# Two transformer layers on eight cores: layer 1's values and router scores from one product, its padded buffers filled by GpSimd during layer 0

## The edit

The router's weights and layer 1's value weights stand side by side in one tile of 136 columns (WVRH and WVRL), and one product of three passes for each tile of tokens gives both, into banks 4 and 5 (VR). ScalarE copies the scores from there to LR ahead of the last root, and copies the values of two tiles ahead of the router's exponential, those of the other two behind the features. Seven filler matmuls, not two, follow the product. GpSimd clears V1, SPLIT and PN's padding in layer 0, ahead of the broadcast of the last inverse, once the tensors that share their place are done with.

```diff
@@ -37,7 +37,7 @@
 DEN_EPS = 1e-05
 WARM_START = 14
 WARM_WEIGHTS = 5
-WARM_FEATURES = 2
+WARM_FEATURES = 7
 WARM_ROUTER = 4
 WARM_SCORES = 2
 WARM_GROUP = 6
@@ -101,11 +101,9 @@
         X1 = sb("X1", [P, TILES, D])
         XH2 = sb("XH2", [P, S], F32R)
         XL2 = sb("XL2", [P, S], F32R)
-        RTH = sb("RTH", [P, E], F32R)
-        RTL = sb("RTL", [P, E], F32R)
         WVO1 = sb("WVO1", [P, 2, P])
-        WV1H = sb("WV1H", [P, P], F32R)
-        WV1L = sb("WV1L", [P, P], F32R)
+        WVRH = sb("WVRH", [P, P + E], F32R)
+        WVRL = sb("WVRL", [P, P + E], F32R)
         WQKH = sb("WQKH", [P, 2 * FB, P], F32R)
         WQKL = sb("WQKL", [P, 2 * FB, P], F32R)
         W1F = sb("W1F", [P, E, HID])
...
@@ -144,7 +142,7 @@
 
             @block.gpsimd
             def _(pool):
-                gpsimd0(pool)
+                gpsimd0(pool, clear_values, clear_features)
                 gpsimd1(pool)
 
             @block.tensor
...
@@ -344,10 +342,13 @@
             chain(nc.gpsimd.tensor_scalar(WQKH[:], WQK[:], 1.0, 1.0, ALU.mult, ALU.mult))
             nc.gpsimd.tensor_tensor(WQKL[:], WQK[:], WQKH[:].bitcast(F32), ALU.subtract).then_inc(weights_split, 1)
             pool.wait_ge(vo1_copied, 1)
-            nc.gpsimd.tensor_scalar(WV1H[:], WVR[:, 0:P], 1.0, 1.0, ALU.mult, ALU.mult)
-            chain(nc.gpsimd.tensor_scalar(RTH[:], WVR[:, P:P + E], 1.0, 1.0, ALU.mult, ALU.mult))
-            nc.gpsimd.tensor_tensor(WV1L[:], WVR[:, 0:P], WV1H[:].bitcast(F32), ALU.subtract)
-            nc.gpsimd.tensor_tensor(RTL[:], WVR[:, P:P + E], RTH[:].bitcast(F32), ALU.subtract).then_inc(weights_split, 1)
+            chain(nc.gpsimd.tensor_scalar(WVRH[:], WVR[:], 1.0, 1.0, ALU.mult, ALU.mult))
+            nc.gpsimd.tensor_tensor(WVRL[:], WVR[:], WVRH[:].bitcast(F32), ALU.subtract).then_inc(weights_split, 1)
+            pool.wait_ge(q_split, PAIRS)
+            pool.wait_ge(o_scaled, 1)
+            clear_values(pool)
+            pool.wait_ge(s_ready, UNITS)
+            clear_features(pool)
             pool.wait_ge(inv_ready, PAIRS)
             sums = RINV[:, 0:2 * TILES].rearrange("p (s t) -> p t s", t=TILES)
             nc.gpsimd.tensor_scalar(RB[:], sums.unsqueeze(3).broadcast_to([P, TILES, 2, DH]), 1.0, 1.0, ALU.mult,
...
@@ -895,6 +896,7 @@
         YT = sb("YT", [P, S])
         RD = sb("RD", [P, TILES, HPG])
         LG = sb("LG", [P, TILES, E])
+        LR = sb("LR", [P, TILES, E])
         LX = sb("LX", [P, TILES])
         SPLIT = sb("SPLIT", [P, 2, 2, SLOT])
         VAR = sb("VAR", [P, TILES, 2 * H1])
@@ -908,6 +910,7 @@
         OVER = sb("OVER", [E, S])
         FREE = sb("FREE", [P, E])
         RANK = sb("RANK", [P, TILES, E])
+        VR = PS[:, 4:6, :].rearrange("p b (h c) -> p (b h) c", c=2 * P)
         KEPT = PS[:, 5, P:P + TILES * E].rearrange("p (t e) -> p t e", e=E)
         PLACE = PS[:, 5, P + TILES * E:P + 2 * TILES * E].rearrange("p (t e) -> p t e", e=E)
         PLACES = sb("PLACES", [E, S])
...
@@ -983,11 +986,11 @@
             def turn_features(u):
 
                 if u == 0:
-                    pe.wait_ge(cleared, 1)
+                    pe.wait_ge(cleared, 4)
                 if u % 2 == 0:
                     pe.wait_ge(pj_normed, u // 2 + 1)
                 if u == 2:
-                    pe.wait_ge(v_copied, 1)
+                    pe.wait_ge(v_copied, TILES)
                 elif u > 2:
                     pe.wait_ge(feats_out, u)
                 for t in range(TILES):
@@ -1143,17 +1146,14 @@
                                             start=(k == 0), stop=(k == 2))
                 last.then_inc(pj_ready, 1)
             for t in range(TILES):
-                for k, (xs, w) in enumerate(((XH2, RTH), (XH2, RTL), (XL2, RTH))):
-                    last = nc.tensor.matmul(PS[:, 4, t * E:(t + 1) * E], xs[:, cols(t)], w[:], start=(k == 0), stop=(k == 2))
-            last.then_inc(logits, 1)
-            for t in range(TILES):
-                for k, (xs, w) in enumerate(((XL2, WV1H), (XH2, WV1H), (XH2, WV1L))):
-                    last = nc.tensor.matmul(PS[:, 5, cols(t)], xs[:, cols(t)], w[:], start=(k == 0), stop=(k == 2))
-            last.then_inc(v_ready, 1)
+                for k, (xs, w) in enumerate(((XL2, WVRH), (XH2, WVRH), (XH2, WVRL))):
+                    last = nc.tensor.matmul(VR[:, t, 0:P + E], xs[:, cols(t)], w[:], start=(k == 0), stop=(k == 2))
+            last.then_inc(vr_ready, 1)
             keep_busy(nc, PS, WQKH[:, 0, :], WQKH[:].rearrange("p f n -> p (f n)"), WARM_FEATURES, 6)
             turn_features(0)
             turn_features(1)
             pe.wait_ge(shifted, 1)
+            pe.wait_ge(v_copied, 2)
             keep_busy(nc, PS, WQKH[:, 0, :], WQKH[:].rearrange("p f n -> p (f n)"), WARM_ROUTER, 4)
             pe.wait_ge(sc_ready, 1)
             for m in range(2):
@@ -1292,24 +1292,29 @@
                 nc.scalar.activation(VAR[:, t, :], VAR[:, t, :], ACT.Sqrt, bias=EPS[:, t:t + 1],
                                      scale=1.0 / FEAT).then_inc(std_ready, 1)
 
+            def copy_values(t):
+                nc.scalar.activation(V1[:, t, :, 0:HD], VR[:, t, 0:P].rearrange("p (h d) -> p h d", d=HD), ACT.Copy,
+                                     scale=RSTD2[:, t:t + 1]).then_inc(v_copied, 1)
+
             for t in range(TILES):
                 if t >= 2:
                     root_of_variance(t - 2)
                 square_projected(t)
             root_of_variance(TILES - 2)
+            act.wait_ge(vr_ready, 1)
+            nc.scalar.activation(LR[:], VR[:, :, P:P + E], ACT.Copy).then_inc(logits, 1)
             root_of_variance(TILES - 1)
             nc.scalar.activation(WARM[:, 4:5], WARM[:, 0:1], ACT.Exp)
+            act.wait_ge(cleared, 4)
+            act.wait_ge(rstd2_ready, 1)
+            for t in range(2):
+                copy_values(t)
             act.wait_ge(shifted, 1)
             nc.scalar.activation(LG[:], LG[:], ACT.Exp).then_inc(expd, 1)
             features(0)
             features(1)
-            act.wait_ge(v_ready, 1)
-            act.wait_ge(cleared, 3)
-            act.wait_ge(rstd2_ready, 1)
-            for t in range(TILES):
-                last = nc.scalar.activation(V1[:, t, :, 0:HD], PS[:, 5, cols(t)].rearrange("p (h d) -> p h d", d=HD),
-                                            ACT.Copy, scale=RSTD2[:, t:t + 1])
-            last.then_inc(v_copied, 1)
+            for t in range(2, TILES):
+                copy_values(t)
             for k in range(UNITS1):
                 g, i = divmod(k, PER_GROUP)
                 square(k)
@@ -1461,7 +1466,7 @@
                 dve.wait_ge(std_ready, 2 * half + 2)
                 return nc.vector.reciprocal(VAR[:, two, :], VAR[:, two, :])
 
-            lg = PS[:, 4, 0:TILES * E].rearrange("p (t e) -> p t e", e=E)
+            lg = LR[:]
             wide = LX[:].unsqueeze(2).broadcast_to([P, TILES, E])
             dve.wait_ge(stats2_ready, TILES)
             for t in range(TILES):
@@ -1530,17 +1535,20 @@
                 nc.vector.tensor_tensor(RES[:, two, :], by_tile(PS[:, 7, :])[:, two, :], X1[:, two, :],
                                         ALU.add).then_inc(res_ready, 1)
 
+        def clear_values(pool):
+            nc.gpsimd.memset(V1[:], 0.0).then_inc(cleared, 1)
+            nc.gpsimd.memset(SPLIT[:], 0.0).then_inc(cleared, 1)
+            pool.wait_ge(cleared, 1)
+            nc.gpsimd.memset(V1[:, :, :, HD:HD + 1], 1.0).then_inc(cleared, 1)
+
+        def clear_features(pool):
+            nc.gpsimd.memset(PN[:, :, :, :, FEAT:SLOT].rearrange("p t b h f -> p (t b h) f"), 0.0).then_inc(cleared, 1)
+
         def gpsimd(pool):
-            pool.wait_ge(added, PAIRS - 1 + TILES)
-            nc.gpsimd.memset(PN[:, :, :, :, FEAT:SLOT].rearrange("p t b h f -> p (t b h) f"), 0.0).then_inc(cleared, 1)
             pool.wait_ge(eps_ready, 1)
             nc.gpsimd.tensor_scalar(RSTD2[:], MV2[:, :, 1], LN_EPS, None, ALU.add).then_inc(spread2_added, 1)
             pool.wait_ge(spread2_added, 1)
             nc.gpsimd.tensor_tensor(RSTD2[:], RSTD2[:], POWER[:], ALU.pow).then_inc(rstd2_ready, 1)
-            nc.gpsimd.memset(V1[:], 0.0).then_inc(cleared, 1)
-            pool.wait_ge(cleared, 2)
-            nc.gpsimd.memset(V1[:, :, :, HD:HD + 1], 1.0).then_inc(cleared, 1)
-            nc.gpsimd.memset(SPLIT[:], 0.0).then_inc(cleared, 1)
             pool.wait_ge(rstd2_ready, 1)
             pool.wait_ge(sc_ready, 1)
             for t in range(TILES):
...
```

More of the change, by code:

```diff
@@ L130, in program @@
         sync0, gpsimd0, tensor0, scalar0, vector0 = layer0(
-            nc, whole, PS, ident, causal, CONST, X1, XS, XH2, XL2, RTH, RTL, WVO1, WV1H, WV1L, WQKH, WQKL, WARM,
+            nc, whole, PS, ident, causal, CONST, X1, XS, XH2, XL2, WVO1, WVRH, WVRL, WQKH, WQKL, WARM,
             IOTA1, SLOT1, CR, EPS, W1F, W2F, w_in, consts1, inverse_dram,
             x, smalls, w_qkv, w_o, w_rkv, w_qk1, w_vo1, w1, w2, norm2, added, stats2_ready, xh2_ready, xl2_ready)
```

(16 more changed lines are left out.)

## What the kernel has to compute

```python
xn = _layernorm(x)
# attention of layer 1
q = (xn @ Wq.T).reshape(b, t, 16, 16); k = (xn @ Wk.T).reshape(b, t, 16, 16)
v = (xn @ Wv.T).reshape(b, t, 16, 8)
phi_q = _feature_map(q, gamma, beta)      # norm over the 16 features, then their products
phi_k = _feature_map(k, gamma, beta)
kv_cum = jnp.cumsum(phi_k[..., :, None] * v[..., None, :], axis=2)
num = jnp.einsum('bhtf,bhtfd->bhtd', phi_q, kv_cum)
...
# router of layer 1
scores = jax.nn.softmax(jnp.einsum('bsd,ed->bse', xn, router_w), axis=-1)
gate_vals, sel_idx = jax.lax.top_k(jnp.swapaxes(scores, 1, 2), 129)
tokens = xn[b_idx, sel_idx]
...
x = x + attention + experts
```

## Where the time went without the edit

| | |
|---|---|
| time, median of 3 runs | 199.74 us (198.06 to 219.4) |
| the profiled execution's own time | 198.34 us |
| span of its slowest core | 196.6 us (cores 195.8 to 196.6) |
| mean granted TensorE clock of the cores | 0.995 to 1.000 |
| PE busy | 186.1 us (95%) |
| VectorE busy | 143.6 us (73%) |
| ScalarE busy | 128.4 us (65%) |
| GpSimd busy | 70.0 us (36%) |
| chain that ended last, by engine | PE 76%; DVE 10%; ACT 5%; DMA 3% |

### One profiled run, no edit

How to read it: one execution, slowest core, us unless ns; L and a number is a source line. 1 busy time by engine, 2 the same in 40 slices (tenths; PEclk the granted TensorE clock), 3 DMA queues, 4 the chain that set the end, 5 groups by cost and what they waited for, 6 DMA issues and landing times.

```text
span 196.6 us, 4339 instructions; the slowest of 8 cores (195.8 to 196.6 us)
## 1 busy us (share of the span) xinstructions
PE 186.1 (95%) x1651; PEld 124.8 (63%) x1651; DVE 143.6 (73%) x316; ACT 128.4 (65%) x285; POOL 70.0 (36%) x78
## 2 busy tenths in 40 slices
PE   6899997999999999999999999997999999899993
PEld 6866663565654746457476467874465584799982
DVE  2677785698897988978777748999997674665541
ACT  3368857588677587765766644879799682376530
POOL 6099980020000000000502013667856860598000
PEclk9999999999999999999999999999999999999999
DMA  5860001604114050230502600000650001747001
GB/s 102 249 253 5 0 0 38 128 2 113 51 32 133 1 163 0 54 110 3 163 0 60 213 0 2 3 2 15 203 216 0 3 0 15 207 105 110 3 0 53
DMA packets 8101, 13.81 MB, mean 70 GB/s; under 512 B 1536, under 2 KB 2304, under 8 KB 8080
## 3 DMA queue, kind: packets, MB, share of 16 engines
q1 hardware_dynamic: 8080, 13.53, 25.2%
HBM read 13.20 MB, written 0.32 MB: 69 GB/s over the span
## 4 chain that ended last, share of the span: by engine, by line
PE 76%; DVE 10%; ACT 5%; DMA 3%; issue 3%; SPq 0%; DVEq 0%
PE PS L426 12%; PE PS L384 10%; PE PS L398 9%; PE PS L1011 6%; PE PS L1026 5%; PE PS L1107 4%; DMA WRAW<-w_qkv 3%; PE PS L1095 3%; DVE NMAX L701 3%; PE PS L446 3%; PE PS L1082 2%; PE PS L994 2%; PE PS L564 2%; PE PS L1124 2%; ACT PR L605 2%
## 5 line engine op out<-in xcount | busy, mean ns | idle before, releaser
L605 ACT ACTIVATE PR<-PS,NMAX 128x512 f32<-128x512 f32 x64 | 43.4, 684 | 24.0 <-DVE NMAX L701 23.8
L701 DVE TENSOR_REDUCE NMAX<-PS 128x2 f32<-128x1024 f32 x32 | 39.0, 1221 | 1.3
L712 DVE COPY PT<-PS 128x512 f32<-128x512 f32 x32 | 22.0, 687 | 11.6 <-PE PS L398 11.6
L384 PE MATMUL PS<-QK 64*128 64x512 f32 x192 | 30.0, 418 | 0.1
L426 PE MATMUL PS<-PT,V 128*64 128x512 f32 x112 | 27.3, 605 | 1.8 <-issue 1.5
L398 PEld LDWEIGHTS PS<-ident,PR 64*128 64x128 f32 x512 | 18.5, 139 | 16.5 <-issue 15.0
L1557 POOL TENSOR_TENSOR A<-A,causal 128x512 f32<-128x512 f32 x16 | 20.0, 1273 | 8.0 <-ACT A L1257 7.8
L398 PE MATMUL PS<-ident,PR 64*128 64x64 f32 x512 | 22.7, 228 | 0.2 <-ACT PT L613 0.2
L1257 ACT ACTIVATE A<-PS 128x768 f32<-128x768 f32 (+2 forms) x16 | 19.2, 1234 | 3.8 <-PE PS L1011 3.6
L613 ACT ACTIVATE PT<-PS 128x512 f32<-128x512 f32 x32 | 19.2, 599 | 2.7 <-PE PS L398 2.6
L342 POOL TENSOR_TENSOR KEY<-KEY 128x512 f32<-128x512 f32 x1 | 1.0, 1041 | 51.1 <-DVE KEY L799 51.1
(11 more groups left out here) (273 smaller groups left out, 346.5 us busy)
## 6 DMA issues: line engine op xcount, KB each, us to landing
W1F<-w SPq DMA_DIRECT2D x8, 256.0 KB, 3.9
W2F<-w SPq DMA_DIRECT2D x8, 256.0 KB, 4.4
GT<-gate_scratch SPq DMA_DIRECT2D x8, 256.0 KB, 6.7
POS<-place_scratch SPq DMA_DIRECT2D x8, 256.0 KB, 4.4
RT<-inverse_scratch SPq DMA_DIRECT2D x14, 128.0 KB, 3.7
WRAW<-w_qkv SPq DMA_DIRECT2D x2, 384.0 KB, 8.6
WRAW<-w_qkv SPq DMA_DIRECT2D x1, 512.0 KB, 7.5
WO<-w_o SPq DMA_DIRECT2D x1, 512.0 KB, 8.8
```

The costliest lines, as they stand in the source:

```text
L384: last = nc.tensor.matmul(PS[:, 2 * (c % 2) + s, :], QK[half, r, 0, qp, cols(i)], QK[half, r, 1, kp, :], start=(qp == 1), stop=(kp == 1))
L605: last = nc.scalar.activation(PR[:, c % 2, s, :], PS[:, 2 * (c % 2) + s, :], ACT.Exp, bias=NMAX[:, c % 2, s:s + 1], accum_out=RSUM[:, c // ...
L701: nc.vector.tensor_reduce(NMAX[:, c % 2, :], PS[:, b:b + 2, :], AX.X, ALU.max, negate=True).then_inc(max_ready, 1)
L712: nc.vector.tensor_copy(turned_half(n, i, 0), PS[:, 4, :].rearrange("p (k q) -> p k q", q=DH)).then_inc(ta_copied, 1)
```

## A guess before measuring

The prediction took VectorE's chain (variance sums, reciprocals, PN) to set the pace at the layer boundary; 0.15 us lost less perhaps 0.05 us gave 0.1 us of 198.3 us, no change: 198.6 us, range 197.3 to 200.4.

## Measured

The kernel needs nearly the same time, 0.43% less.

| | before | after |
|---|---|---|
| time, median | 199.58 us (198.06 to 219.4, 21 runs) | 198.54 us (198.03 to 218.29, 21 runs) |
| ratio after to before | | 0.9957, 95% interval 0.994 to 0.9975 |
| the profiled execution's own time | 198.34 us | 198.44 us |
| span of its slowest core | 196.6 us | 196.7 us |
| PE busy | 186.1 us | 186.3 us |

The change made the kernel 0.43% faster, 0.25% to 0.6%, and that is about 1 us in the medians. The two profiled executions do not show it: they took 198.34 and 198.44 us. This is the puzzle of the case.

A forecast was written before the change was run, and what follows sets the result against it.

The forecast's parts named there:

- The five added fillers gain nothing on the path: TensorE, opening of layer 1: fillers at 0.34 us or less each; TensorE still arrives about 127.2 and waits for PN.
- The twelve router matmuls' 1.3 us of TensorE, filled again by the fillers: TensorE, end of layer 0: twelve matmuls at 0.11 us fall away, about 1.3 us, which five fillers fill again.
- The copy of the scores delays the last root by 0.15 us: ScalarE: a 0.23 us copy ending near 126.0 starts the root, second reciprocal and PN some 0.15 us later.
- Reading the scores from SBUF saves 0.05 us: Reading the scores from SBUF: perhaps 0.05 us less, set against the 0.15 us lost.
- Two value copies before the exponential do not hold up the router: ScalarE: two 0.29 us copies precede the exponential, ending near 128.6, about when VectorE has finished its second scaling.
- GpSimd's moved fills win nothing: GpSimd: fills leave layer 1, where it afterwards idled 2.97 us for SPLIT, for an idle stretch in layer 0; no gain.
- The way to slower, 203 us: Late layer 0 fills (4 us) slow VectorE or the inverse, longer ScalarE order delays the router's sort: together 4.5 us.

## Review

### Why the prediction was right in its verdict, and what it missed

The main cause: the change is 0.43% faster because its five additional fillers keep TensorE's clock up at the opening of layer 1, in executions where before it fell. Before, 45 of 376 core records showed a mean granted clock of 0.985 to 0.991 (struck cores) and a median span of 197.9 us; the rest had 0.994 or more and 196.2 us. After, none of 156 was struck, and the median was 196.1 us. With the five fillers taken out of the kernel after, 7 of 60 were struck again (198.0 us, the others 196.1), and with all seven out 46 of 80, at 200.14 us for the kernel. In profiles of two variants with two fillers, the struck core ran at 1.2 GHz for about 3.4 us from 127.3 or 127.5 us on, and the path from the feature transposes to the first squares took 5.64 and 5.53 us; on another core of the same execution it took 4.06.

The time of an execution is that of its slowest core, so one struck core of eight is enough. Of 32 executions of the kernel before that were run beside the experiments, 15 had one, with a median of 199.67 us and none below 199.44; the 17 without had a median of 198.78. Of the executions behind the 0.43%, 12 of 18 before the change took 199.45 us or more, and none of 18 after it took over 199.29. The clocks of those 18 before, the profiled one aside, are not on record, but by these times most of them had a struck core, and the median of 199.58 us comes from such executions. The 198.78 us without a struck core still stand 0.3 us above the median of 198.47 us of the 18 after the change, though the median spans of the cores agree (196.2 and 196.1 us); that remainder is not explained, and the two were not run side by side. How often they come differs by chip, 33 of 200 cores on one and 12 of 176 on another, and why is open.

The Trainium skill, in "TensorE: Matmul & The Clock Gate", section "What's actually happening", says that the clock is set by how busy TensorE was recently, and that this watching runs freely and does not start anew with the kernel. The traces agree as far as they go: the clock fell behind products of 8 and 128 columns in one variant and behind 1.56 us of idle time in another, and on some cores and not on others of one program.

Point by point:

- **The verdict.** The prediction was no change, 198.6 us within 197.3 to 200.4; it came to 198.54 us. That the number fits so well is luck. It started from 198.3 us, the one profiled execution of the kernel before, which had no struck core, and not from that kernel's median of 199.58 us. Its sum was a loss of 0.1 us, which gives 198.4 from that start and 199.7 from the median; the measured change is a gain of 0.43%, whose interval excludes a loss and no change.
- **The five added fillers gain nothing on the path.** This step failed. It was true of the one execution that was read, where the clock stayed up: there the transposes start at 127.67 before and 127.70 after, 0.14 us behind PN in both. It missed what fillers are for. The clock in the page of one slowest core reads as full throughout, and the prediction took that for the kernel's state in every execution. On a struck core TensorE does set the pace, and 1.5 to 1.6 us are lost.
- **The twelve router matmuls' 1.3 us of TensorE, filled again by the fillers.** Right in what came of it: the last filler ends at 127.29 us (127.46 before), and TensorE waits 0.41 us for PN. The price given for a filler, 0.34 us or less, was too high: five of them on top of 127.46 less 1.3 would have ended near 127.86, behind PN. Seven took 1.81 us together. The room has its worth: with seven fillers behind the separate products only 1 of 92 cores was struck, but the cores' median rose by 0.7 us, and the kernel took 199.78 us.
- **The copy of the scores delays the last root by 0.15 us.** Wrong: it delayed nothing. The root began 0.03 us later than before, and so did the variance sums ahead of it. The copy began at 125.68 us and took 0.20 us, done before VectorE's last sum released the root at 125.92. The joint product had been put 0.1 us too late.
- **Reading the scores from SBUF saves 0.05 us.** No run shows this term: the two operations of VectorE that read them took 0.18 and 0.19 us before, and 0.17 and 0.19 after, and they are not on the chain.
- **Two value copies before the exponential do not hold up the router.** Right, and milder than thought: they took 0.61 us together, the exponential ended at 128.40 instead of 128.6 us, and VectorE went on without a wait.
- **GpSimd's moved fills win nothing.** Right as far as shown. With the fills alone moved, 9 of 72 cores were struck and the ratio was 0.9986 (0.9938 to 1.0033). In the profile after the change they run from 107.64 to 112.10 us, and the next instruction of GpSimd waits 2.12 us for its input.
- **The way to slower, 203 us.** It did not come about: the inverse was spread at 114.22 us, 114.20 before.

Of the parts of the change, the fillers cause the gain and the joint product makes room for them ahead of PN. With the moved fills put back into layer 1, 0 of 36 cores were struck, but only one execution gave a time, 198.76 us. A small effect of these fills, some 0.2%, is not excluded.

### What to carry to other kernels

When a change adds work that only keeps TensorE busy, do not judge it from one profile: look at the granted clock and span of every core over many executions, as a stretch at 1.2 GHz on one core of eight sets the time of the whole (12% of the cores were struck here, but 15 of 32 executions). Profiles picked as typical can miss it: here the pair agreed within 0.1 us while the medians stood 1 us apart. Fill the thin stretch only up to the moment at which the next operand is ready, and make room for the fillers by merging small products, since fillers that run past that moment lengthen the path of cores that were never struck (0.7 us in the median here), for the sake of a few.

### What the runs showed of the hardware

- One stretch at half the clock, 3.4 us long, cost 1.5 to 1.6 us on a path that was mostly TensorE's (5.53 to 5.64 us against 4.06 on other cores of the same executions), and 1.5 to 1.9 us in the median span of the core.
- A high busy share did not keep the clock up. Twelve matmuls of 8 columns, each listed at 0.25 us and 0.11 us apart, are counted as busy: on a struck core PE was busy for 3.18 of the 3.40 us before the clock fell. The kernel with the joint product and two fillers, busy for 2.11 of 3.40 us, was struck about as often (7 of 60 against 33 of 200 on the same chip).
- The frequency goes with the number of 512-column fillers behind the joint product: 46 of 80 cores without any, 7 of 60 with two, 0 of 192 with seven. The first two ran on different chips, but the order of the chips is the other way: the kernel before was struck on 7% of the cores where the kernel without fillers ran, and on 17% where that with two ran.
